# Projection and attention in one block with shared PSUM banks, and the last chunk's split moved behind eleven maxima

### What does this kernel compute?

```python
x = x + attn_a(layernorm(x), w_qkv, w_proj)        # 16 heads of 8, causal, rotary
x = x + ffn(layernorm(x), router_w, w1_all, w2_all)  # top 2 of 8 experts
x = x + attn_b(layernorm(x), wq, bq, wk, bk, wv, bv, wo, bo, rot_cos, rot_sin)
x = x + ffn(layernorm(x), router_w, w1_all, w2_all)

# both attentions, with q, k, v of (4, 16, 1024, 8):
p = softmax(q @ k.T / sqrt(8))
y = (p @ v) joined over heads @ w_out
```

### Which lines change?

`project` no longer opens a block and buffers of its own. It returns its parts by engine as functions, and `attend` calls them at the head of its own engine programs. Both share one PSUM tensor of eight banks (`banks`): `psT` is the bank of `psO`, `psJ` lies in the banks of `psB`, and `psV` in banks of `psA` (first attention) or `psB`. The buffers `xT`, `full`, `rest` and `turned` are views of the attention's `weights`. In place of the join, each engine waits on the semaphores it needs. The two subtractions `rests` of the last chunk leave the end of the projection and are called before the twelfth use of a `psA` bank in the first round. In the diff, the functions that were only indented otherwise are left out.

```diff
+PSUM_BANKS = 8
+RESTS_AT = 12
...
-        xT = sb("xT", [P, 2, CHUNK], F32)
-        full = sb("full", [P, 2, 2, CHUNK], F32)
-        turned = sb("turned", [P, 2, 2, CHUNK], F32)
-        rest = sb("rest", [P, 2, 2, CHUNK], F32)
-        psT = psum("psT", [P, CHUNK])
-        psJ = psum("psJ", [P, NJ, CHUNK])
-        psV = psum("psV", [P, 2, CHUNK])
+    xT = work[:, 0:2, :]
+    full = work[:, 2:6, :].rearrange("p (k s) t -> p k s t", s=2)
+    rest = work[:, 6:10, :].rearrange("p (k s) t -> p k s t", s=2)
+    turned = work[:, 10:14, :].rearrange("p (k s) t -> p k s t", s=2)
+    psT = banks[:, PSUM_BANKS - 1, :]
+    psJ = banks[:, MAX_SLOTS:MAX_SLOTS + NJ, :]
+    psV = banks[:, 0:2, :] if rope else banks[:, MAX_SLOTS + NJ:MAX_SLOTS + NJ + 2, :]
...
             chunks(dve, steps, 2)
-            rests(0, CHUNKS - 1)
             if after is not None:
                 after(dve)
...
+    def last_rests(dve):
+        rests(dve, 0, CHUNKS - 1)
+
+    taken_all = (taken, NJ * (CHUNKS + 1)) if rope else (full_ready, FULL_FROM + 2 * CHUNKS)
+    return Projection(sync, gpsimd, scalar, vector, tensor, late_stores, last_rests, (xT_ready, CHUNKS),
+                      (v_stored, 2 + CHUNKS), (v_ready, 2 + CHUNKS), taken_all, (part3, 4 + 2 * CHUNKS), ready)
...
-        psA = psum("psA", [P, MAX_SLOTS, CHUNK])
-        psB = psum("psB", [P, SCORE_SLOTS, CHUNK])
-        psO = psum("psO", [P, CHUNK])
+        banks = psum("banks", [P, PSUM_BANKS, CHUNK])
+        psA = banks[:, 0:MAX_SLOTS, :]
+        psB = banks[:, MAX_SLOTS:MAX_SLOTS + SCORE_SLOTS, :]
+        psO = banks[:, PSUM_BANKS - 1, :]
+        projection = projecting(banks, weights)
...
-            late_stores(sp)
+            projection.sync(sp)
+            projection.late_stores(sp)
             load(0, 1)
...
+            projection.gpsimd(pool)
+            pool.wait_ge(*projection.v_stored)
             copy_values(0, 0)
...
+            projection.scalar(act)
+
+            for signal in (projection.split, projection.xT_used, projection.taken):
+                act.wait_ge(*signal)
             act.sem_inc(exp_done, SCORE_SLOTS)
...
+            projection.vector(dve)
+            dve.wait_ge(*projection.xT_copied)
             dve.memset(psO[:, :], 0.0).then_inc(set_up, 1)
...
                     use += 1
+                    if rnd is first and use == RESTS_AT:
+                        projection.last_rests(dve)
...
+            projection.tensor(pe)
+            for signal in (projection.xT_copied, projection.v_stored, projection.taken) + projection.ready:
+                pe.wait_ge(*signal)
             pe.sem_inc(c_done, WEIGHT_GROUPS)
             pe.wait_ge(set_up, 2)
```

More of the change, by code:

```diff
@@ L1 @@
+from collections import namedtuple
 from contextlib import ExitStack
@@ L203, in load_quad, with project @@
                 sp.dma_start(plane(buf, rows, e, to).rearrange("p (x t) -> p x t", t=T), src).then_inc(loaded[q], 16)
-def project(nc, outer, name, X, norm, W, V, qk_parts, parts, stored, ident, early, arrivals={}, load_inputs=None,
-            before=None, weights_ready=None, after=None, first_pool=None, first_dve=None):
+Projection = namedtuple("Projection", ("sync", "gpsimd", "scalar", "vector", "tensor", "late_stores", "last_rests",
+                                       "xT_copied", "v_stored", "xT_used", "taken", "split", "ready"))
+def project(nc, outer, name, X, norm, W, V, qk_parts, parts, stored, ident, early, banks, work, arrivals={},
+            load_inputs=None, before=None, weights_ready=None, after=None, first_pool=None, first_dve=None, ready=()):
     rope = "q_turned" in W
@@ L227, in project @@
     first_chunks = (0, 1) if arrivals else (1,)
[L228 to L236, removed]
-        xT = sb("xT", [P, 2, CHUNK], F32)
-        full = sb("full", [P, 2, 2, CHUNK], F32)
-        turned = sb("turned", [P, 2, 2, CHUNK], F32)
-        rest = sb("rest", [P, 2, 2, CHUNK], F32)
-        psT = psum("psT", [P, CHUNK])
-        psJ = psum("psJ", [P, NJ, CHUNK])
-        psV = psum("psV", [P, 2, CHUNK])
[L246 to L258, removed]
-            p = k % 2
-            sp.wait_ge(part3, i * 4 + (2 * k + 2 + 4))
-            for s in range(2):
[L263 to L267, removed]
-                    else:
[L269 to L311, removed]
-                if rope:
[L313 to L325, removed]
-            if rope:
[L327 to L374, removed]
-            else:
[L376 to L408, removed]
-                        half = slice(p * CHUNK, (p + 1) * CHUNK)
-                        for w, (to, table) in enumerate(((full, W["cos"]), (turned, W["sin"]))):
-                            dve.wait_ge(projected, i * (2 * NJ) + (NJ * k + 2 * s + w + 1))
-                            dve.tensor_tensor(to[:, p, s, :], psJ[:, 2 * s + w, :], table[:, half],
-                                              ALU.mult).then_inc(taken, 1)
-                    else:
-                        dve.wait_ge(projected, i * (2 * NJ) + (NJ * k + s + 1))
-                        if s == 0:
-                            dve.tensor_scalar(full[:, p, s, :], psJ[:, s, :], W["gain"], W["gain_bq"],
-                                              ALU.mult, ALU.add).then_inc(full_ready, 1)
-                        else:
-                            dve.tensor_scalar(full[:, p, s, :], psJ[:, s, :], W["bk"], None,
-                                              ALU.add).then_inc(full_ready, 1)
-                if not rope:
-                    dve.wait_ge(v_ready, i * 2 + (k + 1 + 2))
-                    dve.tensor_tensor(V[:, bass.ds(i * 128 + k * 64, 64), 0:D],
-                                      psV[:, p, :].rearrange("p (a d) -> p a d", d=D),
-                                      W["bv"].rearrange("p (a d) -> p a d", d=D), ALU.add).then_inc(v_stored, 1)
-            chunks(dve, steps, 2)
-            rests(0, CHUNKS - 1)
-            if after is not None:
-                after(dve)
-        @block.tensor
-        def _(pe):
-            pe.sem_inc(v_ready, 2)
-            def transpose(i, k):
-                pe.wait_ge(normed, i * (2 * CT) + (CT * k + CT))
-                if k:
-                    pe.wait_ge(xT_ready, i * 2 + k)
-                for u in range(CT):
-                    last = pe.transpose(psT[:, flat(u)], xn[:, k % 2, flat(u)], ident)
-                last.then_inc(transposed, 1)
-            transpose(0, 0)
-            if weights_ready is not None:
-                pe.wait_ge(*weights_ready)
-            def steps(i, k):
-                p = k % 2
-                pe.wait_ge(xT_ready, i * 2 + (k + 1))
-                for w, side in enumerate(sides):
-                    if rope:
-                        pe.wait_ge(taken, i * (2 * NJ) + (NJ * k + w + 1))
-                    else:
-                        pe.wait_ge(full_ready, i * 4 + (2 * k + w + 1))
-                    pe.matmul(psJ[:, w, :], W[side], xT[:, p, :], start=True, stop=True).then_inc(projected, 1)
-                    if w == NJ // 2 - 1 and follows(i, k):
-                        transpose(i, k + 1)
-                pe.wait_ge(v_stored, i * 2 + (k + 1))
-                if rope:
-                    for u in range(CT):
-                        mm = pe.matmul(psV[:, p, flat(u)], xT[:, p, flat(u)], W["v"], start=True, stop=True)
-                else:
-                    wv = W["v"].rearrange("c (kb g d) -> c g kb d", g=2, d=D)
-                    for h in range(CHUNK // HT):
-                        for g in range(2):
-                            mm = pe.matmul(psV[g * HT:(g + 1) * HT, p, h * HT:(h + 1) * HT],
-                                           xT[:, p, h * HT:(h + 1) * HT], wv[:, g], start=True, stop=True)
-                mm.then_inc(v_ready, 1)
-            chunks(pe, steps)
@@ new lines, in sem @@
+    def sem(n):
+        return outer.enter_context(nc.semaphore(f"{name}_{n}"))
+    xT = work[:, 0:2, :]
[5 more added lines that the diff above has]
+    psV = banks[:, 0:2, :] if rope else banks[:, MAX_SLOTS + NJ:MAX_SLOTS + NJ + 2, :]
+    xn, normed, transposed, passed, take_stats, take_root, invert, centre, scale = norm
@@ new lines, in project, with store @@
+    xT_ready = sem("xT_ready")
+    projected = sem("projected")
+    taken = sem("taken")
+    v_ready = sem("v_ready")
+    v_stored = sem("v_stored")
+    full_ready = sem("full_ready")
+    part1 = sem("part1")
+    rest1 = sem("rest1")
+    part2 = sem("part2")
+    part3 = sem("part3")
+    def store(sp, i, k):
+        p = k % 2
+        sp.wait_ge(part3, i * 4 + (2 * k + 2 + 4))
+        for s in range(2):
+            for r in range(PARTS):
+                src = parts[:, p, s, r * CHUNK:(r + 1) * CHUNK]
+                if rope:
+                    dst = qk_parts[s][r].rearrange("d b h t -> h d b t")[
+                        :, :, bass.ds(i + k // 2, 1), p * CHUNK:(p + 1) * CHUNK]
+                else:
+                    dst = qk_parts[s][r].rearrange("h p t -> p h t")[
```

(199 more changed lines are left out.)

### Where does the old version spend its time?

One profiled execution on the slowest core, in us unless ns is written; L12 is line 12 of the kernel. 1 busy time (PEld: TensorE's weight loads), 2 busy tenths in 40 slices (PEclk: granted clock), 3 DMA queues, 4 the chain that ended last, 5 costly groups with the idle time before them and its releaser, 6 DMA issues. The chain is left out here.

```text
span 1639.4 us, 33327 instructions
## 1 busy us (share of the span) xinstructions
PE 1524.8 (93%) x11648; PEld 641.0 (39%) x11648; DVE 1380.0 (84%) x3454; ACT 1131.0 (69%) x2232; POOL 248.5 (15%) x401
## 2 busy tenths in 40 slices
PE   5599999999999899975999999999999999998998
PEld 3233344343343367641133333333333333323766
DVE  6798988888988178885999999999999999933787
ACT  4517766767767777753088887888778877887776
POOL 5702222222212211142020000000000000001110
PEclk9859999999999999986599999999999999999999
DMA  5521111111110000038601111111211112000000
GB/s 155 141 79 32 46 47 33 60 33 57 37 49 14 2 2 0 0 58 136 151 2 31 31 31 31 31 32 32 31 31 32 31 31 31 2 3 1 14 19 20
DMA packets 100994, 65.56 MB, mean 40 GB/s; under 512 B 62744, under 2 KB 85656, under 8 KB 100848
## 3 DMA queue, kind: packets, MB, share of 16 engines
q1 hardware_dynamic: 100848, 63.66, 17.4%
HBM read 46.06 MB, written 17.56 MB: 39 GB/s over the span
## 5 line engine op out<-in xcount | busy, mean ns | idle before, releaser
L1150 DVE TENSOR_REDUCE ab_maxima<-ab_psA 128x1 f32<-128x512 f32 x1024 | 631.8, 683 | 7.5 <-PE ab_psA L1219 6.8
L1115 ACT ACTIVATE ab_weights<-ab_psB 128x512 f32<-128x512 f32 x1024 | 527.8, 604 | 131.7 <-PE ab_psB L1266 131.6
L1115 ACT ACTIVATE aa_weights<-aa_psB 128x512 f32<-128x512 f32 (+1 forms) x640 | 303.1, 562 | 127.5 <-PE aa_psB L1266 127.0
L1219 PE MATMUL ab_psA<-K,Q 64*128 64x512 bf16 x1024 | 271.1, 403 | 16.7 <-DVE ab_maxima L1124 13.8
L1266 PE MATMUL ab_psB<-Q,K 64*128 64x512 bf16 x2048 | 274.7, 377 | 0.6
L1288 PE MATMUL ab_psO<-ab_weights,ab_values 128*9 128x512 f32 x2048 | 267.8, 595 | 0.4 <-ACT ab_weights L1115 0.4
L1150 DVE TENSOR_REDUCE aa_maxima<-aa_psA 128x1 f32<-128x512 f32 (+2 forms) x384 | 222.9, 639 | 30.9 <-PE aa_psA L1219 30.7
L1219 PEld LDWEIGHTS ab_psA<-K,Q 64*128 64x128 bf16 x1024 | 77.4, 94 | 303.4 <-DVE ab_maxima L1150 260.8
L1219 PE MATMUL aa_psA<-K,Q 64*128 64x512 bf16 (+3 forms) x768 | 181.6, 345 | 8.2 <-DVE aa_maxima L1145 6.0
L1266 PE MATMUL aa_psB<-Q,K 64*128 64x512 bf16 (+3 forms) x1536 | 175.4, 326 | 0.2
L1288 PE MATMUL aa_psO<-aa_weights,aa_values 128*9 128x512 f32 (+3 forms) x1536 | 154.5, 489 | 14.1 <-ACT aa_weights L1115 12.0
(11 more groups left out here) (153 smaller groups left out, 1491.8 us busy)
## 6 DMA issues: line engine op xcount, KB each, us to landing
Q<-q_parts_b SPq DMA_DIRECT2D x288, 32.0 KB
K<-k_parts_b SPq DMA_DIRECT2D x288, 32.0 KB
Q<-q_parts_a SPq DMA_DIRECT2D x64, 96.0 KB
K<-k_parts_a SPq DMA_DIRECT2D x64, 96.0 KB
q_parts_a<-qk_split SPq DMA_DIRECT2D x24, 128.0 KB, 2.4
k_parts_a<-qk_split SPq DMA_DIRECT2D x24, 128.0 KB, 2.4
q_parts_b<-qk_split SPq DMA_DIRECT2D x24, 128.0 KB, 2.8
k_parts_b<-qk_split SPq DMA_DIRECT2D x24, 128.0 KB, 3.2
```

What stands on the lines that cost most here:

```text
L1115: act.activation(weights[:, weight_slot(b, r, unit), 0:n], psB[:, unit % SCORE_SLOTS, 0:n], ACT.Exp, scale=SCALE).then_inc(exp_done, 1)
L1150: dve.tensor_reduce(maxima[:, s].rearrange("p (j t) h -> p j t h", t=KB)[:, j:j + pairs, qt, half:half + 1], bank[:, 0:pairs * n].rearrang ...
L1219: mm = pe.matmul(bank[:, xx * n:(xx + 1) * n], span(Q[q], 0, e, x + xx, P * qt, P), span(K[q], 0, e, x + xx, CHUNK * half, n), start=xx == ...
```

### How long did it take before?

| | |
|---|---|
| time, median of 3 runs | 1641.11 us (1640.55 to 1645.43) |
| profiled execution | 1641.11 us, span 1639.4 us |
| TensorE (PE) busy | 1524.8 us, 93% |
| VectorE (DVE) busy | 1380.0 us, 84% |
| ScalarE (ACT) busy | 1131.0 us, 69% |
| GpSimd (POOL) busy | 248.5 us, 15% |
| maxima of the second attention (DVE) | 631.8 us, 1024 of 683 ns |
| maxima of the first attention (DVE, both kinds) | 222.9 us and 152.2 us |

### What was predicted before the run?

The prediction took each attention block's start as the bound, with the maxima's trip through DRAM behind other transfers in the sync queue. It summed 1641.1 + 8 (second attention) + 2 (first) = 1651 us, range 1643 to 1655.

### Faster or slower?

Slower: a run takes 0.9% more time than it did.

The changed kernel takes 1657.38 us (median of 4 runs, 1654.51 to 1658.82) where the kernel before, run beside it, takes 1643.23 us: a ratio of 1.009 with a 95% interval of 1.0069 to 1.011. It is slower by 14.2 us. The profiled execution took 1657.3 us with a span of 1655.6 us, against 1639.4 us before, 16.2 us more.

A forecast was written before the change was run, and what follows sets the result against it.

The forecast's parts named there:

- the first attention's term: First attention's start: last stores move from 81.16 to about 88.5, row store leaves near 110.7 instead of 108.37, about 2 us lost.
- the second's: Second attention's start: last stores leave near 777.5 instead of 768.99, row store near 820 instead of 811.85, about 8 us lost.
- The first maximum of the second attention: VectorE free from 758.3, quad 0's last loads issued by 763.9: first maximum at about 767 instead of 770.63, 3.5 us gained.
- The forecast's strongest way to the other side: Sync queue catches up as X loads (6.02 us) and stalls shrink; each early start keeps 2 us, 1637 us; faster 0.10.

### Why was the prediction right in its direction and too small?

The main cause of the loss is the order of the sync queue. The two subtractions of the last chunk were moved behind eleven maxima; the last stores wait for them, and the loads of the next quads (a quad is four heads) and the store of the first row of maxima stand behind these stores in the one queue, so the first scores of each attention come later. With the queue's order alone changed, so that quad 1's loads go ahead of the last stores, the kernel takes 1640.79 us against 1657.38 us, although the subtractions come as late. With the subtractions ahead of the maxima it takes 1639.37 us, and with them behind 23 maxima 1672.07 us. The kernel before takes 1641.86 us in the same runs.

Point by point:

- The forecast was 1651 us with a range to 1655, slower; measured were 1657.38 us. The direction and the mechanism were right, and the size was too small: 10 us were forecast and 14.2 us came. Of the 6.4 us between forecast and measurement, 3.0 us are the first attention's term, -0.7 us the second's, about 2 us lie in neither start, and 2.1 us are the kernel before itself, which took 1641.1 us in the runs that the forecast started from and 1643.23 us beside the changed kernel.
- For the second attention about 8 us were forecast, from stores that leave 8.5 us later and a row store (the store of the first row of maxima to DRAM) that had less than 1 us to spare. The stores left 8.35 us later, counted from the last V addition (the end of VectorE's projection work but for the two subtractions), the row store 6.9 us later and the first exponential 7.3 us later. That term held. (The forecast put the last parts at 778 and the stores that wait for them at 777.5; the half microsecond changes nothing.)
- The first maximum of the second attention was forecast 3.5 us earlier, gated by quad 0's loads. It was 3.6 us earlier, and TensorE's wait there ended on a load of K.
- The step that failed is the term of the first attention, "about 2 us lost". It measured 5.0 us, by the first exponential. The term was the later departure of the row store alone, put at the end of the loads (110.7). The store did leave at 111.51, but what held it last was not the queue, which was free at 110.76: TensorE waited 5.77 us for quad 1's loads before it transposed quad 0's maxima, and VectorE's copy of them ended at 111.42. That the departure came so near the forecast is in part luck. The early start was there in this attention too, quad 0's maxima end 1.9 us earlier, and was lost in this wait. With quad 1's loads ahead of the last stores the wait is gone and the store leaves at 107.61.
- The same term put at nothing how long that store then takes: 6.6 us from issue to landing, where it took 3.4 us before. Before, it left 5.1 us after the end of the last load issue (103.23 to 108.37); after, only 0.75 us (110.76 to 111.51), with the DMA engines still busy for 0.36 of the time from 110 to 112 (0.13 from 106 to 108 before). Leaving 3.1 us later and landing 3.2 us more slowly would make 6.3 us; TensorE had had 1.3 us of other work to spare behind the landing, and 5.0 us are left.
- The remaining 2 us of the median, or 4 us of the profiled execution, lie in neither attention's start. From the start of the last exponential of the first attention to the last V addition, that execution took 199.2 us (567.6 to 766.8), where the kernel before took 195.2 us. Of the other kernels with the same merged block, the one with 23 maxima took 194.5 us there and the one with the subtractions first 194.2 us, but the one with the loads first 198.6 us, in the slowest of its ten executions. So the merged block does not always bring these 4 us, and the medians of the last two, no higher than that of the kernel before, speak against a steady cost.

  The trace shows TensorE's granted clock at means of 0.76 and 0.67 of full speed there, against 0.93 and 0.90 before. By windows of 2 us the changed kernel has the lower of the clock's two levels (0.50, 1.2 GHz) throughout 572 to 576 and 582 to 586, the kernel before only in 574 to 576. In the ten microseconds up to 570 TensorE was busy for 7.3 us in the changed kernel and for 6.7 us before, at 1.00 in both.

The kernel before, by windows of 10 us (width, then busy time and count of PE, PEld, DVE, ACT and POOL, then granted clock, DMA share, GB/s):

```profile
565.00:575.00 10.00, 6.92 (x43) 5.29 (x44) 4.76 (x22) 3.43 (x6) 1.04 (x1) 0.93 0.00 0
575.00:585.00 10.00, 9.76 (x44) 5.61 (x43) 6.45 (x33) 7.45 (x13) 2.08 (x2) 0.90 0.01 2
```

The changed kernel, the same windows:

```profile
565.00:575.00 10.00, 7.25 (x49) 3.99 (x42) 2.02 (x5) 4.80 (x10) 2.68 (x3) 0.76 0.00 1
575.00:585.00 10.00, 8.12 (x30) 5.62 (x29) 4.61 (x28) 2.72 (x5) 0.00 (x0) 0.67 0.00 0
```

Each kernel has one profile here, and the kernel before by itself spreads over 5 us (1639.36 to 1644.42). How many executions have this dip, and what sets it off, was not tried and stays open.

- The forecast's strongest way to the other side was that the queue would catch up in the second attention, with shorter loads of X (which that attention reads back from DRAM in another order) and shorter stalls. It hardly did: from the last stores to the end of these loads the queue took 41.9 us before and 41.3 us after, of which the eight loads of X were 6.02 and 5.85 us.

One more thing that the forecast took for granted is borne out by the runs: an early start of the maxima is worth nothing measurable while the row's trip through DRAM stands behind the queue. With the join gone and the subtractions ahead of the maxima, VectorE had the second attention's rows 3.4 us before the queue could take them (806.95 and 810.35), and the ratio to the kernel before was 0.9991 (0.9980 to 1.0001).

A sentence of the Trainium skill bears on this queue. "DMA: Bandwidth & Descriptors", section "Issuing engines are not separate DMA queues", says of starting DMAs on several engines that it "will only save the time on the sequencer it takes to initiate the DMA, which is usually small relative to the DMA itself." Over a series of small loads that time was not small here: issuing the 36 loads of quad 1 in the second attention, of 32 KB each, kept the sync queue of the kernel before from 772.84 to 785.60, 0.35 us for each, while the DMA engines had a busy share of only 0.33 to 0.43 from 774 to 786. Issuing some of them from another engine was not tried.

### What carries over to other kernels?

Before work is moved later on an engine that has slack, look at which queue issues its results and what is issued behind them: the sync queue took its items in order, and two subtractions, 1.28 us together, moved by eleven maxima, held back 72 loads in the second attention and the one store that the next stage waits for (the queue issued nothing from 776.92 to 786.61). The same move was harmless when the next quad's loads, which do not depend on it, were issued first (1640.79 us instead of 1657.38 us). And a stage's early start is a gain only if the last of its waits also moves: here the last wait was the row of maxima, and its queue was busy until just before it.

### What did the runs show of the hardware?

In these traces a small store took the longer to land, by and large, the sooner it was issued behind a run of loads in the same queue. The first attention's first row store is 24 KB. Its landing (from issue to arrival) took 6.6 us when it was issued 0.75 us after the end of the last load issue (the changed kernel), 6.7 us at 0.77 us (subtractions behind 23 maxima), 5.5 us at 1.79 us (subtractions ahead of the maxima), 2.7 us at 3.59 us (quad 1's loads ahead of the last stores) and 3.4 us at 5.14 us (the kernel before). In the first three it landed 7.3 to 7.5 us after the end of the last load issue, though its own issue came at different times in between. The median over all 16 such stores of that attention in the kernel before is 1.4 us. These two rows, of the kernel before and of the changed kernel, are from the view of DMA issues around this store (the last number is the landing in us):

```profile
max_rows_dram<-aa_max_rows SPq DMA_DIRECT2D x1, 24.0 KB, 3.4
```

```profile
max_rows_dram<-aa_max_rows SPq DMA_DIRECT2D x1, 24.0 KB, 6.6
```

The Trainium skill, "DMA: Bandwidth & Descriptors", section "Queues, rings and completion order", says that on each DMA engine the descriptors of a queue are consumed in ring order. The landings here agree with that: the store takes longest where it stands closest behind the loads. No run moved the loads and nothing else, so that the ring's order is the reason is not shown.
